# Post-norm attention and FFN on eight cores: FFN work spread over the attention steps, head groups interleaved, loads in pieces

**Trace summary.** The page is one execution under the profiler, slowest core; times in us unless marked ns, Lnnn a source line. Parts: engine busy times, 40 slices in busy tenths (PEclk is TensorE's granted clock), DMA queues, the critical chain, the costliest instruction groups (busy, mean ns, idle before and its releaser), DMA issues.

```text
span 684.6 us, 18607 instructions; the slowest of 8 cores (676.5 to 684.6 us)
## 1 busy us (share of the span) xinstructions
PE 589.8 (86%) x6508; PEld 338.5 (49%) x6592; DVE 365.1 (53%) x791; ACT 534.0 (78%) x593; POOL 70.0 (10%) x64
## 2 busy tenths in 40 slices
PE   2799999999988899999899999988878786787843
PEld 0365555665544456655455666544444443443411
DVE  0364555335556663336666532544764755855583
ACT  0346999999988899999899999987668687565523
POOL 4000000000000000000000000000170330433020
PEclk9999999999999999999999999999889999798976
DMA  8999621002101110011020000000000001001103
GB/s 135 175 232 341 120 47 17 18 18 48 34 1 33 32 33 17 18 33 33 17 45 20 18 2 2 2 1 2 1 33 33 32 32 62 33 32 63 63 32 123
DMA packets 10312, 34.80 MB, mean 51 GB/s; under 512 B 1520, under 2 KB 1648, under 8 KB 9328
## 3 DMA queue, kind: packets, MB, share of 16 engines
q0 software_dynamic: 4176, 18.88, 13.4%
q1 hardware_dynamic: 6048, 14.72, 6.3%
HBM read 35.69 MB, written 8.39 MB: 64 GB/s over the span
## 4 chain that ended last, share of the span: by engine, by line
PE 43%; ACT 29%; DVE 11%; issue 10%; DMA 4%; ACTq 1%; DVEq 1%; another core or an unknown queue 1%; POOL 0%; SPq 0%; POOLq 0%
ACT PT L537 29%; PE ps_sc L480 10%; PE ps_pv L509 10%; PE ps_j L463 8%; PE ps_j L435 7%; PE ps_j L444 6%; DMA bv_s<-bvrep 2%; DMA wq<-wqg 2%; DVE on_s L645 1%; PE ps_sc L492 1%; DVE bn L682 1%; DVE bn L683 1%; DVE zf L606 1%; DVE yqT L599 1%; DVE raw L581 1%
## 5 line engine op out<-in xcount | busy, mean ns | idle before, releaser
L537 ACT ACTIVATE PT<-ps_sc 128x1024 bf16<-128x1024 f32 x512 | 497.9, 1022 | 83.2 <-PE ps_sc L480 49.7
L509 PEld LDWEIGHTS ps_pv<-va,PT 128*128 128x128 bf16 x4096 | 192.5, 99 | 84.9 <-issue 24.6
L509 PE MATMUL ps_pv<-va,PT 128*128 128x65 bf16 x4096 | 208.0, 195 | 14.7 <-DVE on_s L645 9.8
L480 PE MATMUL ps_sc<-qT,kT 64*128 64x512 bf16 x960 | 189.5, 391 | 14.1 <-ACT PT L537 10.6
L463 PE MATMUL ps_j<-wfq,yqT 128*128 128x512 bf16 x234 | 72.3, 420 | 18.1 <-DVE yqT L599 12.9
L435 PE MATMUL ps_j<-xT,wk 128*128 128x512 bf16 x224 | 71.7, 393 | 16.1 <-DMA xT<-xTc 12.1
L444 PE MATMUL ps_j<-wv,xT 128*128 128x256 bf16 x512 | 80.8, 279 | 0.0
L435 PE MATMUL ps_j<-xT,wq 128*128 128x512 bf16 x226 | 75.5, 397 | 1.7 <-issue 1.3
L480 PEld LDWEIGHTS ps_sc<-qT,kT 64*128 64x128 bf16 x960 | 46.8, 93 | 47.1 <-issue 23.0
L593 DVE TENSOR_TENSOR va<-ps_j,bv_s 128x512 bf16<-128x512 f32 x32 | 22.1, 693 | 75.8 <-PE ps_j L444 36.1
L444 PEld LDWEIGHTS ps_j<-wv,xT 128*128 128x128 bf16 x512 | 39.9, 99 | 34.0 <-issue 30.3
(11 more groups left out here) (55 smaller groups left out, 324.5 us busy)
## 6 DMA issues: line engine op xcount, KB each, us to landing
xr<-x POOLq DMA_DIRECT2D x4, 2048.0 KB, 55.4
out<-zf SPq DMA_DIRECT2D x16, 512.0 KB, 2.6
wst<-wfh SPq DMA_DIRECT2D x16, 256.0 KB, 2.7
xT<-xTc POOLq DMA_DIRECT2D x3, 1024.0 KB, 30.6
wk<-wkg POOLq DMA_DIRECT2D x8, 256.0 KB, 4.4
wq<-wqg POOLq DMA_DIRECT2D x8, 256.0 KB, 3.8
wv<-wvg POOLq DMA_DIRECT2D x4, 512.0 KB, 9.9
xT<-xTc POOLq DMA_DIRECT2D x2, 512.0 KB, 9.6
```

The source lines that it names most:

```text
L480: i = e.matmul(ps_sc[:, n % 2, half * 512:(half + 1) * 512], kT[r0:r0 + 64, g % 2, hp, kt * 128:(kt + 1) * 128], qT[r0:r0 + 64, hp, qc * 5 ...
L509: i = e.matmul(ps_pv[:, half, t * 65:t * 65 + 65], PT[:, n % 4, half * 512 + t * 128:half * 512 + (t + 1) * 128], va[:, g % 2, kt, h * 65: ...
L537: e.activation(PT[:, n % 4, :], ps_sc[:, n % 2, :], AF.Exp, bias=SHIFT, scale=0.125).then_inc(exp_done, 1)
```

**Timings so far.**

| | before |
|---|---|
| median of 3 runs (range) | 687.93 us (687.07 to 737.81) |
| profiled execution, its own time | 686.47 us |
| its span, slowest core; all cores | 684.6 us; 676.5 to 684.6 us |
| TensorE matmul busy | 589.8 us, 86% |
| ScalarE busy | 534.0 us, 78% (exponentials alone 497.9 us) |
| VectorE busy | 365.1 us, 53% |
| GpSimd busy | 70.0 us, 10% |
| chain that ended last | TensorE 43%, ScalarE 29%, VectorE 11%, issue 10%, DMA 4% |

**Computes.**

```python
def reference(x, wq_w, wq_b, wk_w, wk_b, wv_w, wv_b, weight, bias):    # x: (8, 2048, 1024) f32
    # attention, 16 heads of 64
    xq = (x @ wq_w.T + wq_b).reshape(bs, seq_len, H, HD)               # same for xk, xv
    xq = apply_rope(xq, cos, sin); xk = apply_rope(xk, cos, sin)       # pairs of even and odd columns
    scores = einsum('bhqd,bhkd->bhqk', q, k) / sqrt(HD)
    out = einsum('bhqk,bhkd->bhqd', softmax(scores), v)
    x = layernorm(x + out)                                             # eps 1e-5, no scale or shift
    # FFN: one 1024x1024 product of operands rounded to fp8 e4m3
    x_mat = quantize_e4m3(x); w_mat = quantize_e4m3(weight)
    return layernorm(x + (x_mat @ w_mat.T + bias))
```

**Patch.**

- Blocks 16 to 27 take the third and fourth groups together, one query chunk after another; the last four blocks (28 to 31, instead of 30 and 31) take half a chunk each for both pairs of a group. qT becomes a ring of 8 blocks, wq of 4 weights.
- Projections of the first three groups end at step 256, K, V and the first Q of the fourth lie in steps 256 to 304, the other Q in later steps.
- FFN tiles 0 to 12 lie in steps 337 to 512, with the halves of the transposition of tile t+1 ahead of the halves of FFN tile t; the layernorms move with them. Weight quantization is done every 12 steps instead of every 20.
- At the start the first chunk of x comes in four pieces instead of two, K and Q of pair 0 alternate by pieces, and one tiny exponential is issued first. Q's first eviction goes to VectorE.
- At the end, tiles 14 and 15 have their statistics in one group, and fp8 copies are made ahead of the f32 normalizations.
- In each step P*V comes ahead of the job matmuls.

```diff
 NSTEP = NB * NT
-SPLIT = 30
+SPLIT = 28
 
 
 def block_of(b):
-    return b // 8, (b % 8) // 2, b % 2
+
+    if b < 16:
+        return b // 8, (b % 8) // 2, b % 2
+    if b < SPLIT:
+        return 2 + b % 4 // 2, (b - 16) // 4, b % 2
+    return 2 + b % 2, 3, (b - SPLIT) // 2
+
+
+def q_block(p, c):
+
+    return 8 * (p // 2) + 2 * c + p % 2 if p < 4 else 16 + 4 * c + p - 4
...
-for _n, _jobs in ((-1, [("K", 0, 0), ("Q", 0, 0)]), (0, [("V", 0, 0), ("V", 0, 1)]), (1, [("K", 1, 0)]),
+for _lo in range(0, 8, 2):
+    for _job in (("K", 0, 0), ("Q", 0, 0)):
+        if _lo == 0:
+            JIDX[_job] = len(JOBS)
+            JOBS.append(_job)
+            JEND[JIDX[_job]] = -1
+        FILL.setdefault(-1, []).append((JIDX[_job], _lo, _lo + 2))
...
-for _g in range(1, 4):
+for _g in (1, 2):
     _run += [("K", 2 * _g, _c) for _c in range(4)] + [("Q", 2 * _g, 0)] + [("V", _g, _i) for _i in range(8)]
     _run += [("K", 2 * _g + 1, _c) for _c in range(4)] + [("Q", 2 * _g + 1, 0)]
-    _run += [("Q", _p, _c) for _c in range(1, 4) for _p in (2 * _g, 2 * _g + 1)]
-place_run(_run, 13, 428)
-LAST_QKV = len(JOBS) - 1
+    if _g == 1:
+        _run += [("Q", _p, _c) for _c in range(1, 4) for _p in (2, 3)]
+place_run(_run, 13, 256)
+_run = [("K", 6, _c) for _c in range(4)] + [("Q", 6, 0)] + [("V", 3, _i) for _i in range(8)]
+_run += [("K", 7, _c) for _c in range(4)] + [("Q", 7, 0)]
+place_run(_run, 256, 304)
+place_run([("Q", _p, 1) for _p in range(4, 8)], 304, 332)
 
 
 
 GROUPS = []
...
-        at(BN1, bn + k, t)
-        at(Y1, y + k, t)
+        at(BN1, min(bn + k, 514), t)
+        at(Y1, min(y + k, 517), t)
...
 
-for _t, _n in ((0, 418), (2, 424), (4, 450), (6, 456), (8, 481), (10, 484), (12, 498)):
-    layernorm1((_t, _t + 1), _n, _n + 3, _n + 4)
-
-transpose(0, 432)
-transpose(1, 434)
-_n = 436
-for _t in range(6):
-    place_run([("F", _t, 0), ("F", _t, 1)], _n, _n + 8)
-    _n += 8
-    transpose(_t + 2, _n - 1)
-place_run([("F", 6, 0), ("F", 6, 1)], 484, 490)
-transpose(8, 490)
-place_run([("F", 7, 0), ("F", 7, 1)], 490, 495)
-transpose(9, 495)
-for _t, _n in ((8, 495), (9, 500), (10, 504)):
-    place_run([("F", _t, 0), ("F", _t, 1)], _n, _n + (5 if _t == 8 else 4))
-    transpose(_t + 2, _n + (5 if _t == 8 else 4))
-place_run([("F", 11, 0), ("F", 11, 1)], 508, 512)
-transpose(13, 512)
-place(("F", 12, 0), 512, 513)
-place(("F", 12, 1), 514, 515)
-place(("F", 13, 0), 515, 516)
-place(("F", 13, 1), 516, 517)
+for _t, _n in ((0, 322), (2, 330), (4, 386), (6, 396), (8, 450), (10, 458), (12, 482)):
+    layernorm1((_t, _t + 1), _n, _n + 4, _n + 5)
+
+
+def tile(t, n, a, b):
+
+    for half in range(2):
+        place(("T", t + 1, half), n, n + a)
+        place(("F", t, half), n + a, n + a + b)
+        n += a + b
+
+
+place(("T", 0, 0), 333, 335)
+place(("T", 0, 1), 335, 337)
+tile(0, 337, 2, 4)
+place(("Q", 4, 2), 349, 353)
+tile(1, 353, 2, 4)
+place(("Q", 5, 2), 365, 369)
+tile(2, 369, 2, 4)
+for _k, _q in enumerate((("Q", 6, 2), ("Q", 7, 2), ("Q", 4, 3), ("Q", 5, 3))):
+    place(_q, 381 + 4 * _k, 385 + 4 * _k)
+tile(3, 398, 2, 4)
+tile(4, 410, 3, 4)
+tile(5, 424, 3, 4)
+tile(6, 438, 3, 4)
+place(("Q", 6, 3), 452, 456)
+place(("Q", 7, 3), 456, 460)
+tile(7, 462, 2, 3)
+tile(8, 472, 2, 3)
+tile(9, 482, 2, 3)
+tile(10, 492, 1, 3)
+tile(11, 500, 1, 2)
+tile(12, 506, 1, 2)
+place(("F", 13, 0), 512, 513)
+place(("F", 13, 1), 515, 516)
 for _t in range(12):
     _n = JEND[JIDX["F", _t, 1]]
-    second(_t, _n + 1, _n + 3, _n + 4)
-second(12, 517, 518, 519)
-second(13, 518, 519, 520)
+    second(_t, _n + 1, _n + 4, _n + 5)
+second(12, 512, 514, 515)
+second(13, 517, 518, 519)
 TAIL = 14
+layernorm1((14, 15), 514, 515, 517)
 for _t in (14, 15):
-    layernorm1((_t,), 514, 515, 516)
+    at(YQ, 516, _t)
     transpose(_t, 518)
 for _k, _t in enumerate((14, 15)):
     for _c2 in range(2):
         place(("F", _t, _c2), 519 + _k, 520 + _k)
-    second(_t, 521 + _k, 522 + _k, 523 + _k)
+    second(_t, 519 + _k, 520 + _k, 521 + _k)
 NEND = 527
 EVAC = {}
...
     kind = JOBS[j][0]
-    return (j < FIRST and kind in "KQ") or (kind == "T" and JOBS[j][1] >= TAIL and JOBS[j][2] == 1)
...
 NQ = 16
-QUANT_AT = {70 + 20 * q: q for q in range(NQ)}
...
 def needs(t):
 
-    return 24 + 2 * (t // 4) + 1 if t < 12 else 30 + (t - 12) // 2
-
-
-def q_read(g, hp, c):
-
-    return 16 * (8 * g + 2 * c + hp + 1)
+    return 19 + 4 * (t // 4) if t < 12 else 29 + 2 * ((t - 12) // 2)
 
 
...
-    qT = sb("qT", (128, 2, S), BF16)
+    qT = sb("qT", (128, 8, 512), BF16)
...
     wk = sb("wk", (128, 2, NC, 128), BF16)
-    wq = sb("wq", (128, 2, NC, 128), BF16)
+    wq = sb("wq", (128, 4, NC, 128), BF16)
+    wv_at = top[0]
     wv = sb("wv", (128, NC, 256), BF16)
...
-    bf_s = sb("bf_s", (128, D), offset=xT_at)
-    zf = sb("zf", (128, 4, D), offset=xT_at + 4096)
-    yq8 = sb("yq8", (128, 2, D), F8, offset=xT_at + 20480)
-    yqT = sb("yqT", (128, 2, NC, 128), BF16, offset=xT_at + 22528)
+
+
+    zf = sb("zf", (128, 4, D), offset=xT_at)
+    bf_s = sb("bf_s", (128, D), offset=wv_at)
...
                 load_wf(q)
-            e.wait_ge(job_mm, LAST_QKV + 1)
...
-            e.dma_start(out=xT[:, 0, 4:8], in_=xt_h[0, :, 4:8]).then_inc(ld_x0b, 16)
+            e.dma_start(out=xT[:, 0, 0:2], in_=xt_h[0, :, 0:2]).then_inc(ld_x0[0], 16)
             e.dma_start(out=wq[:, 0], in_=wq_h[0]).then_inc(ld_wq[0], 16)
+            for k in range(1, 4):
+                e.dma_start(out=xT[:, 0, 2 * k:2 * k + 2], in_=xt_h[0, :, 2 * k:2 * k + 2]).then_inc(ld_x0[k], 16)
...
                 load_q(2 * g + 1)
+            e.wait_ge(wq_dve, 6 * NQ)
             for gi, ts in enumerate(GROUPS):
                 for i in ts:
-                    e.wait_ge(y_ok, i + 1)
+                    e.wait_ge(y_ok, i + 1 if i < TAIL else NT)
...
-                                     qT[r0:r0 + 64, hp, qc * 512:qc * 512 + 512],
+                                     qT[r0:r0 + 64, q_block(2 * g + hp, qc) % 8, :],
...
-                    q0 = 1536 + 256 * (b - SPLIT)
+                    q0 = 256 * hp
...
-                if kt % 2 == 0 and b % 8 == 0:
+                if kt % 2 == 0 and b in (0, 8, 16, 18):
...
+                for m in PV_AT.get(n, ()):
+                    pv(m)
                 for j, lo, hi in FILL.get(n, ()):
                     job_part(j, lo, hi)
-                for m in PV_AT.get(n, ()):
-                    pv(m)
 
...
+            e.wait_ge(warm_ok, 1)
+            e.activation(lnv[:, 0:1], lnv[:, 0:1], AF.Exp, bias=0.0, scale=1.0)
...
+            e.memset(lnv[:, 0:1], 0.0).then_inc(warm_ok, 1)
...
-                    e.wait_ge(rope, 4 * (u - 2) + 2)
+                    if u == 1:
+                        e.wait_ge(ld_bias, 32)
+                    else:
+                        e.wait_ge(rope, 4 * (u - 2) + 2)
...
+                    elif t == 0:
+                        e.wait_ge(wq_dve, 6 * NQ)
...
-                        e.wait_ge(sc_done, q_read(g - 1, p % 2, c))
-                    dst = qT[:, p % 2, c * 512:(c + 1) * 512]
+                        e.wait_ge(sc_done, 16 * (q_block(p, c) - 7))
+                    dst = qT[:, q_block(p, c) % 8, :]
...
                     e.wait_ge(nrm, k + 3)
-                    t0 = 12 + 2 * (b - SPLIT)
+                    t0 = 12 + 2 * hp
...
                 if i >= TAIL:
-                    e.wait_ge(job_mm, JIDX["T", i - 2, 1] + 1)
-                    e.tensor_scalar(yq8[:, i % 2, :], xr[:, i, :], mv[:, s, 0:1], rstd[:, s:s + 1],
-                                    ALU.subtract, ALU.mult, saturate=False).then_inc(yq_dve, 1)
                     e.wait_ge(yq_dve, i - TAIL + 1)
                 e.tensor_scalar(xr[:, i, :], xr[:, i, :], mv[:, s, 0:1], rstd[:, s:s + 1],
                                 ALU.subtract, ALU.mult).then_inc(y_ok, 1)
+
+            def last_fp8(i):
+                s = i % 4
+                e.wait_ge(rs1, 2 * (GROUP_OF[i] + 1))
+                e.wait_ge(job_mm, JIDX["T", i - 2, 1] + 1)
+                e.tensor_scalar(yq8[:, i % 2, :], xr[:, i, :], mv[:, s, 0:1], rstd[:, s:s + 1],
+                                ALU.subtract, ALU.mult, saturate=False).then_inc(yq_dve, 1)
 
             for n in range(-1, NEND):
                 for j in EVAC.get(n, ()):
...
                     if i >= 4:
                         e.wait_ge(y_ok, i - 3)
```

More of the change, by code:

```diff
@@ L72, in place_run @@
                 JEND[j] = n
-for _n, _jobs in ((-1, [("K", 0, 0), ("Q", 0, 0)]), (0, [("V", 0, 0), ("V", 0, 1)]), (1, [("K", 1, 0)]),
+for _lo in range(0, 8, 2):
[5 more added lines that the diff above has]
+        FILL.setdefault(-1, []).append((JIDX[_job], _lo, _lo + 2))
+for _n, _jobs in ((0, [("V", 0, 0), ("V", 0, 1)]), (1, [("K", 1, 0)]),
                   (2, [("Q", 1, 0), ("K", 0, 1)]), (3, [("V", 0, 2), ("V", 0, 3)]), (4, [("K", 1, 1)]),
@@ L83 @@
 _run = [("Q", _p, _c) for _c in (2, 3) for _p in (0, 1)]
-for _g in range(1, 4):
+for _g in (1, 2):
```

(71 more changed lines are left out.)

**Predicted.** ScalarE's exponentials were taken to set the mid-kernel pace, waits for VectorE the FFN end; 313 us to step 256, then 65, 29 and 210 us, and 40 less 4 us after the last exponential, gave 653 us, 80% range 632 to 672.

**Outcome.** New time over old: 1.0489, so slower.

| | before | after |
|---|---|---|
| median of 4 runs (range) | 687.51 us (687.07 to 737.81) | 720.70 us (719.86 to 722.59) |
| ratio to before, 95% interval | | 1.0489 (1.046 to 1.0518) |
| span of the profiled execution, slowest core | 684.6 us | 718.6 us |
| TensorE, ScalarE, VectorE busy | 589.8, 534.0, 365.1 us | 602.1, 537.0, 371.9 us |
| mean granted TensorE clock of that core | 0.957 | 0.935 |

What follows compares the result with a forecast made beforehand.

Steps and rivals of the forecast that it cites:

- Steps up to 256 stay as they are: Start to step 256: pace as before, ending at 316 us, less 3 for the earlier start, 313 us.
- P*V ahead of the job matmuls counts as zero: Order within each step: P*V first costs zero, since it waits for the same exponential as the scores ahead of it.
- Steps 256 to 304 in 65 us: K, Q and V of the last group there: 1.5 more matmuls a step, about 1.35 us each step, 65 us.
- 1.17 us a step from step 333 on: Steps 333 to 512, with spread FFN tiles: 1.17 us each, estimated between 1.02 and 1.72, 210 us.
- The FFN stage lost its pace because TensorE waited for evictions, and the new interleaving cures it: From step 436: 1.72 us an exponential, TensorE waiting 13.4 and 8.9 us for VectorE; transpositions written ahead cover the evictions.
- 4 us less after the last exponential: After the last exponential, where 40 us of the span remained before: reordering takes perhaps 4 us.
- The earlier start, 3 us: Kernel start: an earlier start brings the end of step 256 from 316 to 313 us.
- The way to the other side: FFN stretch: VectorE's in-order queue and lower clock keep 1.72 us a step, 308 us, about 750 us total; slower 0.04.

**Why the prediction was wrong.**

A gain of 35 us was forecast, to 653 us; the kernel took 720.7 us, 33 us more than before. The sum behind the 653 us is one of the span, which was 718.6 us.

The main cause: VectorE works in program order, and the new schedule puts other work of VectorE's directly ahead of the few results that TensorE and ScalarE wait for; the order, P*V ahead of the job matmuls, makes those waits dearer. Four such defects were taken away by edits: that order, quantizations just ahead of a normalization, output activations placed at block borders, and GpSimd's additions beside VectorE's rope, which slow it. With all four away at once the kernel took 685.98 us, 0.2% under the kernel before. That is 35.0 us less, as much as the whole measured loss. (That kernel leaves out the FFN bias on 1016 of 1024 columns, so it shows the price and is no repair.)

Why even then nothing is gained: steps 416 to 512 and the tail became 45.5 us shorter, steps 32 to 416 75 us longer. From the starts of the exponentials, about 18 us of these 75 are the work moved there: 14 us in steps 256 to 304, where TensorE is full, and 4 us in steps 320 to 416. The rest, some 57 us, are holes, and with the four defects away about 25 us of holes remain. By this estimate a schedule without the holes would gain 45 less 18 us, some 27 us; no run shows that such a schedule exists.

- **Steps up to 256 stay as they are: this step of the sum failed, by 27 us.** Step 256 was put at 313 us and came at 340.2 us. Of this 21.4 us lie in steps 32 to 256, and most of the rest in the start. The weight quantization, every 12 instead of every 20 steps, was not looked at. At steps 192 and 240 it stands directly ahead of the normalization in VectorE's queue. With the quantizations in mid-block alone the kernel gained 10.8 us.
- **P*V ahead of the job matmuls counts as zero: failed, by 8.5 to 9 us.** The argument that it waits for the same exponential as the scores holds for 15 steps in 16. At a block's start P*V also waits for VectorE's normalization of the block before. With P*V first, the job matmuls wait behind it, and the hole in front of the next scores becomes longer: TensorE's waits for the normalization in steps 32 to 256 were 19.5 us (5.7 before), and 12.0 us with the job matmuls first again. Undone alone in the changed kernel it gave 8.5 us; done alone in the kernel before it cost 1.4%, 696.4 against 687.6 us.
- **Steps 256 to 304 in 65 us: right in size.** They took 67.3 us. With TensorE full a step took 1.32 us: three matmuls of 512 columns at 0.22 us, scores at 0.32 us and P*V at about the same. That price was in the sum. The last step was not: it took 4.74 us, because the Q that the next scores need was projected only then, and TensorE stood 3.36 us for its rope.
- **1.17 us a step from step 333 on: this step failed, by 39 us.** It took 436.6 to 686.0 us, 1.39 us a step. The figure was an interpolation between two measured paces, without looking at which of the new placements meet. Undisturbed steps with two FFN matmuls did take 1.10 us; the rest is holes. With GpSimd's bias addition cut to 8 of 1024 columns the kernel gained 9.0 us: in the changed schedule that addition coincides with two ropes on VectorE, whose multiplications took 2.0 and 2.6 us instead of 0.42, and ScalarE stood 5.7 and 5.8 us for statistics behind them. With three output activations moved away from the borders it gained 4.3 us; there, ScalarE had stood for a scalar queued behind rope and normalization, and most of the wait came back elsewhere.
- **The FFN stage lost its pace because TensorE waited for evictions, and the new interleaving cures it: right in the effect.** Steps 416 to 512 took 126.5 instead of 164.1 us, and those waits are gone from the top of the list. These steps also hold the FFN matmuls of about nine token tiles instead of twelve, and no run separates that from the interleaving.
- **4 us less after the last exponential: low.** It was 7.9 us.
- **The earlier start, 3 us: wrong in sign.** The first exponential came at 26.6 us instead of 22.8 us on the slowest core, and at 24.7 to 26.9 us instead of 22.8 to 24.3 us over all cores. That was not tried separately, so which of the load pieces, the order of the loads or the alternating matmuls does it is open.
- **The way to the other side was named rightly and rated at 4%.** VectorE's in-order queue and a lower clock were its mechanism, and steps 320 to 416 did run at a granted clock of 0.86 (0.98 before). It did not need 1.72 us a step, since the earlier steps were hurt as well.

Not settled: the 21 us that steps 320 to 416 cost over before without the four defects. Steps over 1.2 us make 18 of them, an estimate from the starts of the exponentials; these holes were not taken apart. Two further gaps, the step 456 of 5.7 us and the fourth step of block 10 of about 3.6 us, were not tried either, nor was an earlier place for the Q of step 304.

**What to carry to other kernels.**

Spreading work costs little up to the pace of the bounding engine: add up the other engine's load per step first (here 0.65 us for scores and P*V plus 0.22 us a matmul, against about 1.0 us), and expect loss beyond it, as in steps 256 to 304 (1.32 us). In a hand-placed schedule, list for each engine what stands in its queue directly ahead of the few instructions that others wait for (here one normalization in 16 steps, and the first Q of a pair). A quantization of 3 us there cost 3.5 us of a step at two borders (4.43 against 0.90 us, 6.21 against 2.75 us) and nothing at a third, at step 144, where VectorE was early enough (1.70 against 1.69 us). And put independent matmuls ahead of a dependent one, not behind it.

**What the runs showed of the hardware.**

- Two VectorE multiplications of two bf16 operands in SBUF took 2.02 and 2.56 us beside GpSimd's f32 additions (4.83 us for two), and 0.43 and 0.42 us when those were short. The Trainium skill says why, in "SBUF — State Buffer", section "SBUF: two separate sides": the port pair that VectorE and GpSimd share is an exclusive lock, and the loser blocks for a whole instruction, if the VectorE operation has two SBUF inputs and GpSimd's reads SBUF. The traces agree: the second multiplication ended at 441.51 us, 0.3 us after the additions (441.23 us), and at the other place of this kind it was again 0.3 us (536.67 and 536.38 us).
- A hole of some microseconds costs more than its length. After the one at step 352, where TensorE stood 1.88 us, the granted clock was 0.50 for 6.8 us, and P*V of one step took 0.60 instead of 0.42 us in the timeline.
- That VectorE and ScalarE keep program order stands in the Trainium skill too, in "PSUM — Partial Sum Buffer", section "Engine vs sequencer instructions". This case agrees: ScalarE left ready scores waiting 3.30 us for another instruction's scalar.
